# Two attentions with all low halves on VectorE, row passes on ScalarE, and the weights prepared inside other stages

## The edit

All low halves are VectorE's. ScalarE copies the chunk out of PSUM (`leave`), scales x (first attention) or divides by the sum (second attention). The weights' high halves go to ScalarE, their low halves to VectorE, once per chunk. The block that prepared weights is gone: its products stand at the end of the first normalisation, its bounds, scales and constants between the steps of the first attention's first chunk, and its bias rows on GpSimd there.

```diff
 # first normalisation, VectorE
+                if isinstance(i, int) and i == CHUNKS - 1:
+                    weights_first()
+                if isinstance(i, int) and i == CHUNKS:
+                    weights_second()
+            def weights_first():
+                dve.wait_ge(k.late_in, 16 * 4)
+                nc.vector.tensor_scalar(scaled[:], k.w_ffn_t[:], k.lnw[:, 0:1], None, ALU.mult).then_inc(s["w_scaled"], 1)
+                nc.vector.tensor_reduce(k.own[:, 1:2], wd[:, 0:half], AX.X, ALU.max, apply_absolute_value=True)
+            def weights_second():
+                nc.vector.tensor_reduce(k.own[:, 4:5], wd[:, half:], AX.X, ALU.max, apply_absolute_value=True)
+                dve.wait_ge(s["w_first"], 4)
+                nc.vector.tensor_scalar(m_qk[:], p_qk, D ** -0.5, None, ALU.mult).then_inc(s["w_qk"], 1)
...
             slots(dve, 2, slot, ahead=2)
+            dve.wait_ge(s["w_second"], 2)
+            nc.vector.tensor_copy(k.m_aug[:, 0:D], p_m).then_inc(s["w_qk"], 1)
...
 # first normalisation, ScalarE, ahead of the last high halves
+                if isinstance(i, int) and i == CHUNKS:
+                    act.wait_ge(k.late_in, 16 * 4)
+                    nc.scalar.activation(w1_square[:], k.w1[:], ACT.Square).then_inc(s["w_squared"], 1)
+                    act.wait_ge(s["w_columns"], 1)
+                    nc.scalar.activation(k.bound[:, 0, :], p_b, ACT.Sqrt, scale=float(D)).then_inc(s["w_rooted"], 1)
 # first normalisation, TensorE, after the last turn
+            pe.wait_ge(s["unit_ready"], CHUNKS - 1)
+            pe.wait_ge(s["w_squared"], 1)
+            for c in range(HC):
+                last = nc.tensor.matmul(p_b[:, c:c + 1], w1_square[:, P * c:P * c + P], k.ones[:, 0:1], start=True, stop=True)
+            last.then_inc(s["w_columns"], 1)
...
 # attentions, ScalarE
+            def leave(c, par):
+                act.wait_ge(s["o_ready"], STEPS * (c + 1))
+                nc.scalar.copy(gathered[:], p_o[par][:]).then_inc(s["gathered_ready"], 1)
+            def scale_x(c):
+                act.wait_ge(s["row_part"], 7 * c + 7)
+                for t in range(TPC):
+                    last = nc.scalar.activation(rows[:, 0, t, :], k.x[:, ds(TPC * c + t, 1), :], ACT.Identity,
+                                                bias=small[:, 5, t:t + 1], scale=small[:, 4, t:t + 1])
+            def divide(c):
+                act.wait_ge(s["x_done"], 6 * c + 2)
+                for t in range(TPC):
+                    last = nc.scalar.activation(rows[:, 3, t, :], r_row[t], ACT.Copy, scale=small[:, 1, t:t + 1])
+            def weights_high(c):
+                nc.scalar.activation(wd_hi, wd, ACT.Copy, scale=k.e_scale[:, 1:2])
+                nc.scalar.activation(w1_hi, w1, ACT.Copy, scale=k.e_scale[:, 3:4]).then_inc(s["split"], 1)
...
 # attentions, GpSimd
-                nc.gpsimd.tensor_tensor(lo[POOL_STEP][:], prob[POOL_STEP][:], hi[POOL_STEP][:],
-                                        ALU.subtract).then_inc(s["lo_pool_ready"], 1)
-            def split_weights(c, part):
...
+            def bias_rows():
...
 # attentions, VectorE
             def lows(f, st):
-                if st == POOL_STEP:
-                    return
...
+            def weights_low(c):
+                dve.wait_ge(s["split"], c + 1)
+                nc.vector.scalar_tensor_tensor(wd_lo, wd, k.e_scale[:, 1:2], wd_hi, ALU.mult, ALU.subtract)
+                nc.vector.scalar_tensor_tensor(w1_lo, w1, k.e_scale[:, 3:4], w1_hi, ALU.mult, ALU.subtract)
...
+                        if is_a and isinstance(c, int) and c == 0:
+                            measure_weights(4 * q + st - 1)
...
+                        if is_a and 4 * q + st == STEPS - 1:
+                            weights_low(c)
...
-            prepare_weights(k)
             attention(k, "a_", adj, adj_in)
```

More of the change, by code:

```diff
@@ L208, in normalise_a @@
         p_t = k.ps("a_p_t", [P, 2, TPC * P], ctx)
+        scaled = k.sb("w_scaled", [P, D], F32, ctx)
+        m_qk = k.sb("w_m_qk", [P, D], F32, ctx)
+        w1_square = k.sb("w_square", [P, HID], F32, ctx)
+        p_first = k.ps("w_p_first", [P, 4, D], ctx)
+        p_w, p_bias, p_qk, p_bq = (p_first[:, i, :] for i in range(4))
+        p_m, p_v, p_b = p_kq[0][:, 0, 0:D], p_kq[0][:, 0, D:2 * D], p_kq[0][:, 1, 0:HC]
         names = ("f_ready", "rows_hi", "rows_lo", "ft_ready", "ft_copied", "kq_ready", "squared", "rooted", "clamped",
-                 "inverted", "unit_ready", "t_ready", "hi_ready", "lo_ready")
+                 "inverted", "unit_ready", "t_ready", "hi_ready", "lo_ready", "w_scaled", "w_first", "w_qk", "w_squared", "w_columns",
+                 "w_rooted", "w_second")
         s = k.once("a_", names, ctx)
@@ L301, in slot @@
                         dve.wait_ge(x_in[part], 16)
-            slots(dve, 2, slot, ahead=2)
+                if isinstance(i, int) and i == CHUNKS - 1:
+                    weights_first()
+                if isinstance(i, int) and i == CHUNKS:
+                    weights_second()
+            wd = k.wd[:].rearrange("p c e d -> p (c e d)")
+            half = HC * E * D // 2
+            def weights_first():
[6 more added lines that the diff above has]
+                nc.vector.tensor_scalar(m_qk[:], p_qk, D ** -0.5, None, ALU.mult).then_inc(s["w_qk"], 1)
+                nc.vector.tensor_scalar(k.bias_row[:, 3, :], p_bq[0:1, :], D ** -0.5, None, ALU.mult).then_inc(s["w_qk"], 1)
+                nc.vector.tensor_scalar(k.w_ffn[:], p_w, D ** 0.5, None, ALU.mult)
+                nc.vector.tensor_tensor(k.bias_row[:, 0, :], p_bias[0:1, :], k.b_ffn[0:1, :], ALU.add)
+            slots(dve, 2, slot, ahead=2)
+            dve.wait_ge(s["w_second"], 2)
+            nc.vector.tensor_copy(k.m_aug[:, 0:D], p_m).then_inc(s["w_qk"], 1)
+            nc.vector.tensor_copy(k.wv_aug[:, 0:D], p_v)
+            nc.vector.tensor_copy(k.wv_aug[:, D:D + 1], k.unaug[:, D:D + 1])
+            dve.wait_ge(s["w_qk"], 3)
+            nc.vector.tensor_scalar(k.m_aug[:, D:2 * D], k.m_aug[:, 0:D], k.m_aug[:, D - 1:D], None, ALU.subtract)
         @block.gpsimd
@@ L388, in slot @@
                     turn(i - 1)
-            slots(pe, 1, slot)
+                if isinstance(i, int) and i == CHUNKS - 1:
+                    pe.wait_ge(k.late_in, 16 * 4)
+                    pe.wait_ge(s["w_scaled"], 1)
+                    nc.tensor.matmul(p_w, k.center[:], scaled[:], start=True, stop=True).then_inc(s["w_first"], 1)
+                    nc.tensor.matmul(p_bias[0:1, :], k.lnb[:], k.w_ffn_t[:], start=True, stop=True).then_inc(s["w_first"], 1)
+                    nc.tensor.matmul(p_qk, k.wq1[:], k.wk1[:], start=True, stop=True).then_inc(s["w_first"], 1)
+                    nc.tensor.matmul(p_bq[0:1, :], k.bq1[:], k.wk1[:], start=True, stop=True).then_inc(s["w_first"], 1)
+            slots(pe, 1, slot, ahead=2)
+            pe.wait_ge(s["unit_ready"], CHUNKS - 1)
[3 more added lines that the diff above has]
+            last.then_inc(s["w_columns"], 1)
+            pe.wait_ge(s["w_qk"], 2)
+            pe.wait_ge(s["w_rooted"], 1)
+            nc.tensor.matmul(p_m, k.unaug_t[:], m_qk[:], start=True, stop=False)
+            nc.tensor.matmul(p_m, k.last_row[0:1, :], k.bias_row[:, 3, :], start=False, stop=True).then_inc(s["w_second"], 1)
+            nc.tensor.matmul(p_v, k.unaug_t[:], k.wv1_t[:], start=True, stop=False)
+            nc.tensor.matmul(p_v, k.last_row[0:1, :], k.bv1[0:1, :], start=False, stop=True).then_inc(s["w_second"], 1)
 def attention(k, tag, adj, adj_in):
@@ L402, in attention @@
     LAG = 3
-    POOL_STEP = 3
     QUADS = STEPS // 4
@@ L416, in attention @@
         p_r = k.ps(tag + "p_r", [P, 2, 512], ctx)
-        names = ("s_ready", "exp_ready", "masked", "hi_ready", "lo_ready", "lo_pool_ready", "o_ready", "gathered_ready",
+        names = ("s_ready", "exp_ready", "masked", "hi_ready", "lo_ready", "o_ready", "gathered_ready",
                  "r_ready", "post", "row_part", "x_done", "split" if is_a else "elu_exp")
         s = {n: k.sem(tag + n, ctx) for n in names}
+        w = k.once("w_", ("bounds", "owned", "all_ready", "e_scale", "wide", "bias"), ctx) if is_a else None
         x_stats = row_stats(k, tag, ctx)
@@ L426, in wait_split @@
         def wait_split(eng, f, st):
-            if st == POOL_STEP:
-                eng.wait_ge(s["lo_pool_ready"], f + 1)
-            else:
-                eng.wait_ge(s["lo_ready"], 3 * f + st + 1)
+            eng.wait_ge(s["lo_ready"], 4 * f + st + 1)
         def wait_used(eng, f, st):
@@ L440, in attention, with eighths @@
         den = p_r[:, :, 0:258].rearrange("p b (t e) -> p b t e", e=129)[:, :, :, D]
+        def eighths(c):
+            flat = [w[:].rearrange("p c e d -> p (c e d)") for w in (k.wd, k.wd_hi, k.wd_lo)]
+            return [[t[:, ds(width // CHUNKS * c, width // CHUNKS)] for t in tensors]
+                    for tensors, width in ((flat, HC * E * D), ((k.w1, k.w1_hi, k.w1_lo), HID))]
         @block.sync
```

(162 more changed lines are left out.)

104 lines of the change are left out of this document (removed).

## The program it belongs to

```python
x = x + gnn0(layernorm(x), adj, Wq, Wk)      # cosine attention; half of it, half of the features
x = x + ffn0(layernorm(x), ln_w, ln_b, W, b) # 30 steps of tanh, silu, layer norm, 128x128 product
x = x + gnn1(layernorm(x), adj, ...)         # softmax attention masked by adj, then elu
x = x + ffn1(layernorm(x), W1, b1, Wg, bg, Wd, bd)  # gelu, the best of 8 experts

# both attentions:
scores = where(adj > 0, keys @ queries.T, -9e15)
out    = softmax(scores) @ values
```

## Baseline

| what | number |
|---|---|
| profiled execution, time / its span | 1437.77 us / 1435.9 us |
| share of the span busy: TensorE, VectorE, ScalarE, GpSimd | 91%, 88%, 76%, 51% |
| 1000 to 1100 us (second attention): TensorE, VectorE, ScalarE, GpSimd busy | 98.47, 95.88, 79.55, 32.75 us |
| 150 to 250 us (first attention): the same | 95.17, 96.38, 70.76, 52.34 us |
| masks (L611) in 150 to 400 us, and in 950 to 1200 us | 92 at 1429 ns; 92 at 1497 ns |
| low halves on VectorE (L619), same windows | 68 at 1315 ns; 69 at 1215 ns |
| VectorE idle before its last scaling (55.6 us) and its last low halves (61.76 us) in the first normalisation | 2.67, 3.23 us |
| last piece of the first normalisation | VectorE, 62.36 us for 0.68 us |

### Its profile

How to read it: one execution, slowest core, us unless ns; L and a number is a source line. 1 busy time by engine, 2 the same in 40 slices (tenths; PEclk the granted TensorE clock), 3 DMA queues, 4 the chain that set the end, 5 groups by cost and what they waited for, 6 DMA issues and landing times. The chain is left out here.

```text
span 1435.9 us, 27702 instructions
## 1 busy us (share of the span) xinstructions
PE 1301.5 (91%) x7722; PEld 809.9 (56%) x7782; DVE 1258.8 (88%) x2260; ACT 1093.5 (76%) x1741; POOL 738.1 (51%) x780
## 2 busy tenths in 40 slices
PE   5589999999995999999999996999999999878695
PEld 4434444444442888899999983344444444334474
DVE  5779999999997999999999998789999999876363
ACT  5567777776763999999999985777888777664573
POOL 3234555455543888888888882123323334226154
PEclk9789999999997999999999998999999999988898
DMA  7035555555526993000000002455555555102330
GB/s 261 1 136 190 202 177 188 191 204 179 193 96 191 335 335 94 0 0 0 0 0 0 0 0 118 150 202 184 197 190 190 204 182 197 58 23 98 97 94 22
DMA packets 64679, 185.93 MB, mean 129 GB/s; under 512 B 4190, under 2 KB 46434, under 8 KB 48116
## 3 DMA queue, kind: packets, MB, share of 16 engines
q1 hardware_dynamic: 61236, 178.40, 36.3%
q0 software_dynamic: 2816, 6.37, 1.3%
q10 hardware_dynamic: 576, 0.53, 0.1%
HBM read 144.71 MB, written 41.09 MB: 129 GB/s over the span
## 5 line engine op out<-in xcount | busy, mean ns | idle before, releaser
L932 PE MATMUL r_p_y<-w_ffn,r_z_t 128*128 128x128 f32 x1920 | 253.1, 275 | 5.1 <-DVE x_rows L1041 1.7
L932 PEld LDWEIGHTS r_p_y<-w_ffn,r_z_t 128*128 128x128 f32 x1920 | 253.1, 192 | 6.9
L567 POOL TENSOR_TENSOR b_lo<-b_prob,b_hi 128x1024 f16<-128x1024 f32 x32 | 79.9, 2498 | 268.9 <-ACT b_hi L538 268.9
L611 DVE SCALAR_TENSOR_TENSOR b_prob<-b_adj,b_prob 128x1024 f32<-128x1024 int32 x128 | 188.2, 1474 | 24.4 <-ACT b_prob L531 24.1
L1004 DVE BATCH_NORM_STATS2 r_parts<-r_z 128x6 f32<-128x256 f32 x480 | 205.8, 520 | 1.3 <-ACT r_z L956 1.3
L1054 POOL TENSOR_TENSOR r_stat<-r_stat,r_minus_half 128x8 f32<-128x8 f32 x120 | 196.3, 1636 | 9.4
L611 DVE SCALAR_TENSOR_TENSOR a_prob<-a_adj,a_prob 128x1024 f32<-128x1024 int32 x128 | 182.2, 1424 | 19.9 <-ACT a_prob L531 19.9
L531 ACT ACTIVATE b_prob<-b_p_s,shift,g_unit 128x1024 f32<-128x1024 f32 x128 | 154.0, 1203 | 52.1 <-PE b_p_s L467 51.8
L997 DVE SCALAR_TENSOR_TENSOR r_h<-r_tanh,r_p_y 128x512 f32<-128x512 f32 x240 | 186.8, 778 | 1.6 <-ACT r_tanh L952 1.5
L531 ACT ACTIVATE a_prob<-a_p_s 128x1024 f32<-128x1024 f32 x128 | 131.0, 1023 | 73.5 <-PE a_p_s L467 73.5
L567 POOL TENSOR_TENSOR a_lo<-a_prob,a_hi 128x1024 f16<-128x1024 f32 x32 | 81.6, 2549 | 181.5 <-ACT a_hi L538 181.5
(11 more groups left out here) (307 smaller groups left out, 2925.5 us busy)
## 6 DMA issues: line engine op xcount, KB each, us to landing
a_adj<-in_adj_t SPq DMA_DIRECT2D x64, 1024.0 KB, 4.8
b_adj<-in_adj_t SPq DMA_DIRECT2D x64, 1024.0 KB, 4.8
sorted_rows<-blank SPq DMA_DIRECT2D x7, 4160.0 KB, 32.7
e_got<-sorted_rows SPq DMA_DIRECT2D x36, 130.0 KB
sorted_rows<-blank SPq DMA_DIRECT2D x1, 4290.0 KB, 34.5
x_rows<-in_x SPq DMA_DIRECT2D x4, 512.0 KB, 7.4
wd_raw<-in_wd SPq DMA_DIRECT2D x1, 2048.0 KB
late<-in_late SPq DMA_DIRECT2D x1, 756.0 KB
```

The source lines that it names most:

```text
L567: nc.gpsimd.tensor_tensor(lo[POOL_STEP][:], prob[POOL_STEP][:], hi[POOL_STEP][:], ALU.subtract).then_inc(s["lo_pool_ready"], 1)
L611: nc.vector.scalar_tensor_tensor(prob[st][:], adj[transfer % ADJ][:, st % 2, :], 0.0, prob[st][:], ALU.is_gt, ALU.mult).then_inc(s["masked ...
L932: last = nc.tensor.matmul(out[:, D * t:D * t + D], z_t[g % R][:, P * t:P * t + P], k.w_ffn[:], start=False, stop=(t == TPC - 1), skip_grou ...
```

## On the chip

Run time went down by 2.2%.

The changed kernel takes 1406.51 us (median of 4 runs, 1404.85 to 1407.38), against 1438.14 us beside it. The ratio is 0.9779, 95% interval 0.9762 to 0.9796.

A forecast was written before the change was run, and what follows sets the result against it. In the attentions TensorE and VectorE were close to a tie, with TensorE bounding at most after the change. 1438.5 us less 9 for the weight stage and 7 for the attentions gave 1422 us, range 1411 to 1433.

The forecast's parts named there:

- The masks: Both attentions: with GpSimd's subtractions and weight splitting gone, sixteen masks at about 1.21 us instead of 1.43 to 1.50 return 3.5 to 4.6 us.
- The rival in which the masks stay long: Attentions: masks stay at 1.43 us without GpSimd's pieces, sixteen chunks cost about 30 us, time about 1459 us; chance of slower 0.08.
- VectorE a little lighter: Attentions: four more low halves add 4.9 us per chunk, but shorter masks and work moved to ScalarE leave VectorE slightly lighter.
- The attentions' term: Both attentions: 0.3 to 0.6 us gained per chunk of 0.8 possible, about 7 us over 16 chunks.
- TensorE's floor: Attentions: TensorE's matmuls, sixteen steps of 2.6 us with the turn to rows, need an estimated 42.7 us per chunk.
- The weight stage: Between normalisation and attention: serial from 63.0 us to TensorE's first score at 76.4; moving it saves about 9 us.
- the halves of the reduction: Weight stage: the 4.41 us reduction splits into two halves fitting VectorE's idle 2.7 and 3.2 us at the normalisation's end.
- The column sums: End of normalisation: ScalarE's last high halves stand behind these (1.87 us); with last matmuls and copies, about 4 us stays.
- The first chunk of the first attention: First chunk: takes VectorE's small pieces, about 4 us, where it has no rows to finish.

## Looking back

### Why the prediction was right in direction and half the size

**The main cause.** 18.9 of the 31.8 us between the two traces come from the attentions, and there for the greater part from GpSimd's large pieces being gone. With the low halves of every fourth step alone put back on GpSimd the kernel took 1430.0 us instead of 1406.5. Of these 23.5 us, 7.8 are that run's own: a delay in the first chunk of the first attention, mostly a wait for a late GpSimd low half, that neither the kernel before nor the changed one has. The later chunks took 43.6 us in the first attention and 43.7 to 44.0 in the second, against 42.6 and 42.5 in the changed kernel and 44.3 and 43.7 before. With the splitting of the weights alone put back on GpSimd, a chunk of the first attention took 42.9 us. So in the second attention the low halves account for all of the gain per chunk. In the first they account for 1.0 of 1.7 us and the splitting for 0.3; the other 0.35 shows in neither run alone and stays open. The copy out of PSUM and the row passes that ScalarE took hardly matter: put back on VectorE, 1408.7 us.

**How GpSimd cost the time.** A mask or low half that is issued while a large GpSimd piece is at work makes no progress until the piece ends: it ends 1.08 to 1.09 us after the piece does, whenever it had begun, and the length that the profile shows contains this wait. So end all 35 masks and low halves of over 1.35 us between 150 and 410 us of the kernel before, all 12 in the kernel with the low halves back on GpSimd, and all 16 in a kernel in which GpSimd subtracts on tiles that nobody uses. An undisturbed one takes 1.2 us. For example, a piece from 198.91 to 201.04 us in the kernel before, and a mask that began at 199.84 and ended at 202.12. In that stretch of the kernel before, 18 of 24 GpSimd low halves meant a mask of 2.1 to 2.3 us; the low half itself took 2.1 to 2.8 us there, up to 3.1 in the second attention, instead of 1.2. The value matmuls wait for both. This is what the Trainium skill, page "SBUF — State Buffer", section "Who interferes with whom", states: a VectorE instruction with both inputs in SBUF and a GpSimd instruction that reads SBUF exclude each other for a whole instruction. The traces agree: after the piece the held instruction still takes 1.08 us, about the 1.13 by which two undisturbed ones start apart. How much of TensorE's wait came from the held mask and how much from GpSimd's own slow piece was not separated; with the low halves back on GpSimd, TensorE's waits in 250 us of the first attention were 3.5 us for VectorE's low halves and 2.1 for GpSimd's. That the hold alone can cost time is shown: four subtractions per chunk on unused tiles, for which nobody waits, took the changed kernel from 1406.5 to 1493.4 us. There VectorE does all low halves and has little room (94.3 of 95.4 us busy); what the hold alone cost in the kernel before was not measured.

**The masks, right.** The forecast read from two masks of 2.28 and 1.21 us that the stretch came from GpSimd and would vanish. The mean fell from 1429 and 1497 ns to 1224 in both attentions. The rival in which the masks stay long did not happen.

**VectorE a little lighter, right, but not by the forecast's sum, and not the point.** In the first attention the forecast's own terms make VectorE heavier, by 0.3 us per chunk: 4.9 for the added low halves and 0.9 for the weights, less 3.5 for the masks, 0.68 for the copy and 1.35 for the row pass. It left out that other VectorE instructions were stretched too: the low halves (1315 ns before, 1223 after, 1.1 us over twelve of them) and one multiplication of 128 x 4 elements (2.09 us before, 0.16 after). Its busy time per chunk went from 42.5 and 42.0 to about 40 us. But with the low halves back on GpSimd VectorE was busy for only 39.3 us of a chunk, and the chunk still took 43.7. What set the chunk was when VectorE's and GpSimd's results came, not how much work VectorE had.

**The attentions' term, mis-sized: 7 us forecast, 18.9 measured.** Two steps failed. The chunk was taken as 43.5 us by counting 92 masks in 250 us. A window that starts and ends somewhere in a chunk can count one or two too many: from one copy out of PSUM to the next the chunk was 44.28 us in the first attention and 43.71 in the second, so 250 us hold 90 to 91.5 masks. TensorE's floor, the time that it alone needs for a chunk, was estimated well, at 42.7; the chunks came out at 42.6 and 42.5. So 1.2 to 1.7 us per chunk were to be had, not 0.8. And the forecast then took only 0.3 to 0.6 of the 0.8, for which it gives no reason; TensorE got all of it, since its waits for low halves fell to 0.3 and 0.1 us in 250.

The forecast had a better measure at hand and did not use it. Before the change TensorE waited 9.7 us in 250 for low halves in the first attention and 4.1 in the second; over the 350.0 and 344.3 us of the attentions that is 13.6 + 5.6 = 19.2 us, close to the 18.9 gained. It also put all of the second attention's wait down to VectorE's low halves, where the line gives 2.1 us of it to GpSimd's.

**The weight stage, mis-sized: 9 us forecast, 11.3 measured.** It was right that the halves of the reduction (2.27 us each) fit into VectorE's idle time and that the stage was serial. About 4 us were said to stay after the normalisation; it was 1.9, from 63.24 us, the end of the last low half, to the first score at 65.12. The column sums did stand ahead of ScalarE's last high halves, but these started at 60.85 us against 60.65 before, so that cost 0.2. The products of the weights ran beside the last low halves. The first chunk of the first attention, where VectorE's small pieces now are, gains nothing and pays back 0.5 us (41.6 us instead of 41.1, from its first mask to that of the next chunk).

The remaining 1.6 us lie between the attentions and behind the second; they were not traced to a cause.

### What to carry to other kernels

Look for one instruction form with two lengths, and see what GpSimd does during the long ones: a piece given to GpSimd to relieve VectorE may hold VectorE up until it ends, and it can make the kernel slower even if nobody waits for its result. Where the engine that seems full is not the one that sets the end, find the loop: here VectorE had less work in the slower kernel. Take the length of a repeated stage from one event to its next occurrence, and the gain to be had from the busy engine's floor, not from counts in a window.

### What was not expected of the hardware

The hold seems to work in both directions, and VectorE without gaps to keep GpSimd out for long. In the changed kernel a tiny GpSimd piece (128 x 4) took 12.17 us, against 1.76 in the kernel before (six of them in 150 to 400 us, 12.18 and 1.77 on average), while VectorE ran masks and low halves back to back, none of them stretched:

```profile
238.78 12.17 POOL L181 TENSOR_TENSOR rstd<-a_variance,minus_half 128x4 f32 x1 [0.19 <-POOL a_variance L179]
...
247.73 1.22 DVE L718 SCALAR_TENSOR_TENSOR a_prob<-a_adj,a_prob 128x1024 f32<-128x1024 int32 x1
248.87 1.22 DVE L724 TENSOR_TENSOR a_lo<-a_prob,a_hi 128x1024 f16<-128x1024 f32 x1
250.10 1.23 DVE L718 SCALAR_TENSOR_TENSOR a_prob<-a_adj,a_prob 128x1024 f32<-128x1024 int32 x1
```

The piece ends at 250.95 us, after the only place in the stretch where VectorE's instructions start 1.23 us apart instead of 1.13 or 1.14. That VectorE's instructions kept it out is read from this coincidence; no run tested it. The piece did not lengthen the chunk, in which TensorE is busy throughout. When GpSimd was given four large pieces per chunk on unused tiles beside the full VectorE, the price was about 5 us per chunk, more than the four holds of about 1 us that were expected: in the first attention three instructions per chunk were held for 1.9 us each.
